# Audio tower on one core: five engine loops written out as 16 chunks in a new order

## The diff under test

The loops on all five engines are gone, and the calls of all 16 chunks stand one by one, in a new order everywhere. The functions that are called stay as they are, except that `size` and `start` no longer have the case of a loop register. `keep_warm(target, n)` issues n products of ones with ones whose result nobody reads; their places and numbers change: 106 of them became 85 in the first part of TensorE's list (the first 20 as before), and 51 became 61 in the last part. No other call is added or removed.

```diff
-    SIZES = [G] * (B // G)
-    STARTS = [c * G for c in range(len(SIZES))]
-    SHIFT = 0
+    SIZES = [G] * 16
+    STARTS = [sum(SIZES[:c]) for c in range(len(SIZES))]
...
-            return SIZES[c] if isinstance(c, int) else G
+            return SIZES[c]
...
-            return STARTS[c] if isinstance(c, int) else c * G + SHIFT
+            return STARTS[c]
```

SyncE's queue, where the loop was and behind it:

```diff
-            with sp.Fori(3, 7) as i:
-                keep_c(i + 3)
-                load(i + 5)
-                cw_in(0, i + 1)
-                cw_in(1, i + 1)
-                cw_in(2, i + 1)
-                cw_in(3, i + 1)
-                store(i)
-                cw_out(i + 2)
-                keep_h2(i + 2)
...
+            cw_out(6)
+            keep_c(8)
+            cw_in(0, 6)
+            cw_in(1, 6)
+            store(4)
+            load(10)
+            keep_h2(6)
+            cw_in(2, 6)
+            load(11)
+            cw_in(3, 6)
+            store(5)
+            keep_c(9)
+            keep_h2(7)
+            cw_out(7)
+            cw_in(0, 7)
+            cw_in(1, 7)
+            cw_in(2, 7)
+            cw_in(3, 7)
+            keep_c(10)
+            cw_out(8)
+            cw_in(0, 8)
+            keep_h2(8)
+            cw_in(1, 8)
+            store(6)
+            cw_in(2, 8)
+            cw_in(3, 8)
             load(12)
-            keep_c(10)
-            cw_in(0, 8)
-            cw_in(1, 8)
-            cw_in(2, 8)
-            store(7)
-            cw_in(3, 8)
-            keep_c(11)
-            keep_h2(9)
             load(13)
             cw_out(9)
+            keep_h2(9)
+            keep_c(11)
             cw_in(0, 9)
```

TensorE's list in the first part:

```diff
-            keep_warm(YB, 9)
+            keep_warm(YB, 7)
+            input_bias()
             time_weights()
-            input_bias()
-            keep_warm(YB, 6)
+            keep_warm(YB, 7)
             turn(0, 0)
-            keep_warm(YB, 5)
+            keep_warm(YB, 7)
+            project_in(0, 0, 0)
             turn_hn(0)
             keep_warm(YB, 2)
+            project_in(0, 1, 0)
             transpose_x(1)
-            project_in(0, 0, 0)
-            keep_warm(YB, 1)
+            keep_warm(YB, 2)
+            project_states(0, 0, 0)
+            project_states(0, 1, 0)
+            project_dt(0, 0, 0)
+            project_dt(0, 1, 0)
             conv(0, 1)
-            project_in(0, 1, 0)
             conv(1, 1)
             conv(2, 1)
-            project_states(0, 0, 0)
-            project_states(0, 1, 0)
+            spread_states(0, 0)
             center(0, 1)
-            project_dt(0, 0, 0)
-            project_dt(0, 1, 0)
-            keep_warm(YB, 18)
-            spread_states(0, 0)
+            keep_warm(YB, 4)
+            project_out(0, 0)
+            keep_warm(YB, 3)
+            center(1, 0)
+            keep_warm(YB, 11)
             turn(0, 1)
```

More of the change, by code:

```diff
@@ L491, in _ @@
-            load(12)
-            keep_c(10)
-            cw_in(0, 8)
-            cw_in(1, 8)
-            cw_in(2, 8)
-            store(7)
-            cw_in(3, 8)
-            keep_c(11)
-            keep_h2(9)
+            cw_in(2, 4)
+            keep_h2(5)
+            keep_c(7)
+            load(8)
+            cw_in(3, 4)
+            cw_out(5)
+            cw_in(0, 5)
+            cw_in(1, 5)
+            cw_in(2, 5)
+            load(9)
+            store(3)
+            cw_in(3, 5)
@@ L527, in _ @@
             cw_in(0, 12)
+            keep_h2(12)
+            store(10)
             cw_in(1, 12)
-            store(10)
+            keep_h2(13)
             cw_in(2, 12)
-            keep_h2(13)
+            store(11)
             cw_in(3, 12)
@@ L692, in _ @@
             yadd(4, 2)
+            residual(4)
             yadd(5, 2)
[L694 to L711, removed]
@@ L712, in _ @@
-            gated(0, 9)
[L713 to L717, removed]
+            yadd(6, 2)
+            gated(1, 4)
+            gated(0, 5)
+            yadd(7, 2)
+            states_lo(0, 5)
+            states_lo(1, 4)
+            yadd(0, 3)
+            ln_rows(0, 6)
+            outer_rows(6)
+            ln_rows(1, 5)
+            ln_rows(2, 4)
+            residual(5)
+            yadd(1, 3)
+            yadd(2, 3)
@@ new lines, in _ @@
+            yadd(3, 3)
+            gated(0, 6)
+            yadd(4, 3)
+            states_lo(0, 6)
+            states_lo(1, 5)
+            gated(1, 5)
+            yadd(5, 3)
+            yadd(6, 3)
+            yadd(7, 3)
+            ln_rows(1, 6)
+            yadd(0, 4)
+            ln_rows(0, 7)
+            ln_rows(2, 5)
+            outer_rows(7)
+            yadd(1, 4)
+            residual(6)
+            yadd(2, 4)
+            yadd(3, 4)
+            yadd(4, 4)
+            gated(0, 7)
@@ new lines, in _ @@
+            yadd(5, 4)
+            states_lo(1, 6)
+            yadd(6, 4)
+            states_lo(0, 7)
+            yadd(7, 4)
+            gated(1, 6)
+            ln_rows(0, 8)
+            yadd(0, 5)
+            outer_rows(8)
+            ln_rows(1, 7)
+            ln_rows(2, 6)
+            yadd(1, 5)
+            yadd(2, 5)
+            yadd(3, 5)
+            yadd(4, 5)
+            gated(1, 7)
+            residual(7)
+            yadd(5, 5)
+            states_lo(0, 8)
+            yadd(6, 5)
@@ L718, in _ @@
+            gated(0, 8)
+            states_lo(1, 7)
+            outer_rows(9)
+            ln_rows(0, 9)
+            yadd(7, 5)
+            ln_rows(1, 8)
+            yadd(0, 6)
+            yadd(1, 6)
+            ln_rows(2, 7)
+            yadd(2, 6)
+            yadd(3, 6)
+            gated(1, 8)
+            yadd(4, 6)
+            states_lo(0, 9)
+            residual(8)
+            yadd(5, 6)
+            states_lo(1, 8)
+            yadd(6, 6)
+            gated(0, 9)
             yadd(7, 6)
@@ L741, in _ @@
             yadd(2, 8)
+            ln_rows(2, 9)
             yadd(3, 8)
-            gated(1, 10)
[L744 to L751, removed]
+            yadd(4, 8)
+            gated(0, 11)
+            yadd(5, 8)
+            states_lo(0, 11)
+            residual(10)
+            states_lo(1, 10)
+            yadd(6, 8)
+            yadd(7, 8)
+            gated(1, 10)
+            ln_rows(0, 12)
             outer_rows(12)
             yadd(0, 9)
-            ln_rows(0, 12)
-            yadd(1, 9)
             ln_rows(1, 11)
             ln_rows(2, 10)
+            yadd(1, 9)
             residual(11)
@@ new lines, in _ @@
+            act.preload_act_table_set("natural_log_exp_and_others")
+            gate_exp(3)
+            act.preload_act_table_set("gelu_and_others")
+            gelu(0, 3)
+            states(1, 4)
+            states(0, 5)
+            head_hi(6)
+            states_hi(1, 4)
+            gelu(1, 3)
+            states_hi(0, 5)
+            weight_rows(3)
+            gelu(2, 3)
+            act.preload_act_table_set("natural_log_exp_and_others")
+            softplus_exp(0, 5)
+            softplus_exp(1, 4)
@@ new lines, in _ @@
+            softplus_ln(0, 5)
+            softplus_ln(1, 4)
+            act.preload_act_table_set("gelu_and_others")
+            gelu(3, 3)
+            head_conv(6)
+            gelu(4, 3)
+            ln_square(0, 6)
+            gelu(5, 3)
+            ln_square(1, 5)
+            ln_square(2, 4)
+            gelu(6, 3)
+            turned(0, 6)
+            gelu(7, 3)
+            to_tokens(2)
+            turned(1, 5)
+            hn_copy(6)
+            turned(2, 4)
+            act.preload_act_table_set("silu_and_others")
@@ new lines, in _ @@
+            silu_x(0, 6)
+            head_hi(7)
+            silu_x(1, 5)
+            silu_gate(0, 6)
+            silu_gate(1, 5)
+            act.preload_act_table_set("gelu_and_others")
+            gelu(0, 4)
+            states(1, 5)
+            states(0, 6)
+            act.preload_act_table_set("natural_log_exp_and_others")
+            gate_exp(4)
+            softplus_exp(0, 6)
+            states_hi(0, 6)
+            states_hi(1, 5)
+            softplus_exp(1, 5)
+            softplus_ln(1, 5)
@@ new lines, in _ @@
+            softplus_ln(0, 6)
+            weight_rows(4)
+            act.preload_act_table_set("gelu_and_others")
+            gelu(1, 4)
+            head_conv(7)
+            gelu(2, 4)
+            ln_square(0, 7)
+            ln_square(1, 6)
+            gelu(3, 4)
+            gelu(4, 4)
+            ln_square(2, 5)
+            gelu(5, 4)
+            gelu(6, 4)
+            turned(1, 6)
+            turned(2, 5)
+            to_tokens(3)
+            turned(0, 7)
+            gelu(7, 4)
@@ new lines, in _ @@
+            act.preload_act_table_set("silu_and_others")
+            silu_x(1, 6)
+            silu_x(0, 7)
+            hn_copy(7)
+            silu_gate(1, 6)
+            silu_gate(0, 7)
+            act.preload_act_table_set("gelu_and_others")
+            gelu(0, 5)
+            states(0, 7)
+            states(1, 6)
```

(390 more changed lines are left out.)

1491 lines of the change are left out of this document (681 added, 810 removed).

## What the kernel has to compute

```python
def reference(x, ...):                                # x: 64 x 250 x 64, float32
    h = _L0_tok_ref(x, w_real, w_imag, phases)        # convolution, 16 taps -> 64 x 235 x 64
    h = h + _L0_attn_ref(_layernorm(h), ...)          # two layers of _ssm_block, sequence length 1
    h = h + _L0_ffn_ref(_layernorm(h), ...)           # 8 experts, the 2 best by softmax weight
    return h

# _ssm_block: layer norm, in-projection to xs and gate, xc = silu(xs * tap + bias),
#   dt = softplus(...), (B, C) = xc @ xw, y = (dt * (B . C) + D) * xc * silu(gate), out-projection, residual
# _L0_ffn_ref, dense over the experts:
    for w1, b1, w2, b2, we in experts:
        acc = acc + we[:, None] * (gelu(xf @ w1 + b1) @ w2 + b2)
```

## Where the time went without the edit

| Quantity | Before |
| --- | --- |
| Median of 3 runs | 738.51 us (738.2 to 738.8) |
| Profiled execution, own time | 741.21 us |
| Profiled execution, span | 739.2 us |
| Mean granted TensorE clock | 0.986 |
| TensorE matmul busy (PE) | 700.7 us, 95% |
| VectorE busy (DVE) | 466.9 us, 63% |
| ScalarE busy (ACT) | 484.8 us, 66% |
| GpSimd busy (POOL) | 391.6 us, 53% |

### Its profile

How to read it: one execution, slowest core, us unless ns; L and a number is a source line. 1 busy time by engine, 2 the same in 40 slices (tenths; PEclk the granted TensorE clock), 3 DMA queues, 4 the chain that set the end, 5 groups by cost and what they waited for, 6 DMA issues and landing times. The chain is left out here.

```text
span 739.2 us, 12383 instructions
## 1 busy us (share of the span) xinstructions
PE 700.7 (95%) x4045; PEld 410.8 (56%) x4045; DVE 466.9 (63%) x884; ACT 484.8 (66%) x589; POOL 391.6 (53%) x295
## 2 busy tenths in 40 slices
PE   8899999989999999999997998999999999999887
PEld 7766664555555555555555554565655555445344
DVE  4452838666767677676755746677785768776432
ACT  1335395848868686858686494776868695858442
POOL 2243525556574647375671834566567646655524
PEclk9999999999999999999999998999999999999999
DMA  5100005031332405060504113142232303151441
GB/s 113 43 0 28 1 16 132 15 108 40 85 77 62 113 17 126 3 146 14 146 13 120 41 48 74 41 121 65 55 81 72 89 14 103 30 134 32 116 98 48
DMA packets 34945, 49.56 MB, mean 67 GB/s; under 512 B 5148, under 2 KB 26576, under 8 KB 34896
## 3 DMA queue, kind: packets, MB, share of 16 engines
q1 hardware_dynamic: 34814, 48.68, 26.2%
q10 hardware_dynamic: 82, 0.26, 0.2%
HBM read 36.86 MB, written 4.33 MB: 56 GB/s over the span
## 5 line engine op out<-in xcount | busy, mean ns | idle before, releaser
L946 ACT ACTIVATE gl<-hid,vcol 128x944 f32<-128x944 f32 x128 | 134.3, 1049 | 92.0 <-PE hid L2307 79.1
L2321 PE MATMUL ysum<-gl,w2s 128*64 128x472 f32 x512 | 132.4, 596 | 17.7 <-DVE ys L1687 17.3
L1687 DVE SCALAR_TENSOR_TENSOR ys<-ysum,vcol,cwb 128x472 f32<-128x472 f32 x128 | 90.2, 705 | 83.2 <-PE ysum L2321 52.6
L624 POOL TENSOR_TENSOR ya<-ys,ya 128x472 f32<-128x472 f32 x96 | 114.9, 1197 | 34.1 <-DVE ys L1687 28.3
L582 POOL TENSOR_TENSOR lnr<-lnve,nhalf 118x8 f32<-118x8 f32 x48 | 79.8, 1667 | 61.4 <-DVE lnve L1544 36.9
L592 POOL TENSOR_TENSOR u<-xc,u 128x944 f32<-128x944 f32 x32 | 70.9, 2218 | 65.0 <-ACT u L906 64.9
L597 POOL TENSOR_TENSOR bcl<-bcp,bch 128x472 fp32r<-128x472 f32 x32 | 40.6, 1271 | 77.8 <-ACT bch L930 77.8
L2307 PE MATMUL hid<-ah,w1h 64*128 64x472 f32 x256 | 60.4, 468 | 2.5 <-ACT gl L946 2.2
L2321 PEld LDWEIGHTS ysum<-gl,w2s 128*64 128x64 f32 x512 | 28.0, 137 | 60.1 <-DVE ys L1687 30.7
L2254 PE MATMUL ring<-xc,wdt 128*128 128x472 f32 x128 | 56.5, 575 | 0.5 <-DVE bcp L1581 0.4
L2248 PE MATMUL ring<-xc,xpw 128*64 128x472 f32 x256 | 56.4, 563 | 0.0
(11 more groups left out here) (215 smaller groups left out, 1445.2 us busy)
## 6 DMA issues: line engine op xcount, KB each, us to landing
cwb<-cw_rows SPq DMA_DIRECT2D x128, 236.0 KB, 5.4
xs<-in_x_dram SPq DMA_DIRECT2D x16, 250.0 KB
cfd<-cf SPq DMA_DIRECT2D x16, 236.0 KB, 2.6
h2d<-h SPq DMA_DIRECT2D x16, 236.0 KB, 2.4
out_dram<-acc SPq DMA_DIRECT2D x16, 234.0 KB
w1f<-in_L_ffn_W_dram SPq DMA_DIRECT2D x2, 256.0 KB
cw_rows<-cwT SPq DMA_DIRECT2D x16, 29.5 KB, 1.6
cwb<-in_L_tok_w_real_dram SPq DMA_DIRECT2D x1, 256.0 KB, 3.9
```

What stands on the lines that cost most here:

```text
L624: pool.tensor_tensor(dst[:, 0:w], ys[e % NYS][:, 0:w], src[:, 0:w], ALU.add)\
L946: act.activation(both(gl[e % NGL], c), pair(hid, c), ACT.Gelu, bias=b1c[:, e:e + 1]).then_inc(gelu_done, 2)
L1687: dve.scalar_tensor_tensor(ys[e % NYS][:, 0:w], YB[:, 0:w], b2c[:, e:e + 1], cwb[:, e, 0:w], ALU.add, ALU.mult)\
L2321: mm = pe.matmul(YB[rows(p), 0:width(c)], w2s[:, e, :], gl[e % NGL][:, half(p, c)], start=True, stop=True)
```

## Measured

New time over old: 0.9833, so faster.

| | Before | After |
| --- | --- | --- |
| Median | 738.65 us (738.2 to 739.01) | 725.47 us (724.6 to 727.47) |
| Ratio to the kernel before, 95% interval | | 0.9833 (0.9806 to 0.986) |
| Profiled execution, own time | 741.21 us | 724.60 us |
| Span | 739.2 us | 722.6 us |
| Mean granted TensorE clock | 0.986 | 0.998 |

The change takes 13.2 us off the median. The profiled executions are 16.6 us apart: the one of before (741.21 us) is slower than all four runs behind the median of 738.65 us, and the one of after is the fastest of its four; the other three had a mean clock of 0.991 or 0.992.

A forecast was written before the change was run, and what follows sets the result against it. The prediction took TensorE to bound the kernel. Its terms were 738.5 - 12 (loop end) - 5 (fill) = 721.5 us, plus 1.5 us for small new holes: 723 us, range 708 to 738 us.

The forecast's parts named there:

- The steady stretch stays as it is: From 230 to 395 us TensorE is busy for 164.05 of 165.00 us, about 40 us a chunk; that work stays.
- 12 us come back where the loop ended: Between 395 and 455 us, 8.5 us of TensorE idle time and about 4.8 us of lost clock; about 12 us back.
- Its mechanism, spread copies queued behind three other transfers: After the loop, spread copies start 2.58 us behind the gating weights, 1.56 us where they follow directly; VectorE, then TensorE, waits.
- 21 fewer fillers in the fill are worth 5 us, if the chain there is that much shorter: In the fill, fillers behind the first 20 shrink from 86 (22.6 us) to 65: about 5 us if the chain shortens.
- Nothing for the loops themselves: Loops on all five engines: the forecast's sum held no term for removing them.
- 1.5 us of small new holes: Added to the sum of 721.5 us for small new holes, no place named: 1.5 us.
- No gain in the drain: In the drain fillers grow by 10, in holes that wait anyway; no gain counted.
- The rival, a slower end by three stalls at chunks 6, 9 and 10 for late copies: Late spread copies at chunks 6, 9 and 10: three stalls of about 6.5 us each, about 746 us; slower 0.18.

## Looking back

### Why the prediction was right in its time and wrong in its parts

The main cause of the 13.2 us is the new order of the fill, the first 100 us, in which chunk 0 runs ahead of the others up to its gating weights. With only that order taken over, and otherwise the old order with its loops written out, the kernel took 0.9858 of the time before (0.9815 to 0.9901), against 0.9947 (0.9915 to 0.9978) with the loops written out alone. With everything taken over but that order, it took 0.9979 (0.9954 to 1.0005), against 0.9833 (0.9806 to 0.986) with all of it. The first pair makes the fill worth 0.9%, 6.6 us of the 738.65 us, and the second 1.5%, 10.8 us; the second is too much, since that kernel also lost some 2.7 us where its old and its new lists join (an estimate from the times of the stores). Behind the fill comes the writing out of the loops, about 3.9 us by its ratio. The order of the other chunks is worth too little to be measured.

In the two traces TensorE's time up to the store of chunk 0's gating weights divides like this. Fillers are the products of ones that nobody reads. (The columns: us, TensorE's busy us, weight loads, VectorE, ScalarE, GpSimd, clock, DMA share, GB/s; the second and third rows hold the fillers alone, with TensorE's busy us and weight loads, clock, DMA share and GB/s.)

```profile
0.00:108.46 108.46, 99.56 (x607) 73.41 (x608) 53.38 (x110) 48.43 (x65) 36.42 (x42) 1.00 0.13 32
0.00:108.46 108.46, 29.88 (x212) 27.71 (x212) 1.00 0.13 32
0.00:100.01 100.01, 24.12 (x170) 21.98 (x170) 1.00 0.14 39
```

The first two rows are before, the third is after, where TensorE was busy for 92.72 us in all. So of the 8.45 us between them 5.8 us are fillers (4.9 us of these behind the first 20), 1.6 us are idle time, and 1.1 us come from a small difference in the real products done by then. The clock is 1.00 in both.

Why the fill needs fewer of them shows in TensorE's timeline. `head` from `xh` and `xl` is the convolution of chunk 1, `ring` from `xc,xpw` are chunk 0's state products, `ring` from `dt,ow` its out-projection, and `ysum` from `ones` are fillers (start us, duration us, group, idle before and who ended it). This is the old order, from the kernel with its loops written out and nothing else:

```profile
30.84 2.24 PE L2490 MATMUL head<-xh,cwh 128*128 128x472 f32 x9
...
33.85 2.25 PE L2490 MATMUL head<-xh,cwl 128*128 128x472 f32 x9
35.94 2.11 PE L2490 MATMUL head<-xl,cwh 128*128 128x472 f32 x9
37.98 1.80 PE L2532 MATMUL ring<-xc,xpw 128*64 128x472 f32 x8
...
42.27 4.18 PE L2435 MATMUL ysum<-ones 128*128 128x128 f32 x36
...
50.63 1.01 PE L2553 MATMUL ring<-dt,ow 128*64 128x472 f32 x4 [0.70 <-DVE dt L1784]
```

and this the kernel after:

```profile
32.75 1.80 PE L2530 MATMUL ring<-xc,xpw 128*64 128x472 f32 x8 [0.20 <-ACT u L981]
34.49 1.95 PE L2536 MATMUL ring<-xc,wdt 128*128 128x472 f32 x4
35.91 2.50 PE L2488 MATMUL head<-xh,cwh 128*128 128x472 f32 x9
38.25 2.13 PE L2488 MATMUL head<-xh,cwl 128*128 128x472 f32 x9
40.22 2.14 PE L2488 MATMUL head<-xl,cwh 128*128 128x472 f32 x9
42.28 0.49 PE L2544 MATMUL ring<-bch,onesr 64*128 64x472 f32 x2
...
45.59 1.01 PE L2551 MATMUL ring<-dt,ow 128*64 128x472 f32 x4 [0.56 <-DVE dt L1782]
```

The old order puts the convolution of chunk 1 (27 products, some 6.5 us) ahead of chunk 0's state products, and then covers chunk 0's wait for ScalarE and VectorE with 18 products of ones, 4.18 us. The new order sends chunk 0 on first and puts that convolution into the wait. Chunk 0's first layer reaches its out-projection at 45.59 instead of 50.63 us. Real work has taken the place of fillers, which is why 21 of them could go. This is read from the two timelines; the lists of the other engines changed in the fill too, and no run moved that one convolution alone.

Point by point:

- *The steady stretch stays as it is.* Right for the sum, not in detail. TensorE's idle time from 110 to 680 us was 18.77 us before and 19.95 us after; holes went at one place and came at others.
- *12 us come back where the loop ended.* This step failed. That stretch did become 12.1 us shorter between the stores of chunks 7 and 9. But the stores elsewhere came further apart: from chunk 0 to chunk 7 it took 286.90 us, against 282.81 us in the old order with its loops written out, and from chunk 9 to chunk 13 163.15 against 158.50 us. From chunk 0 to chunk 13 the new order took 532.33 us and that old order 534.35 us, so that 2.0 us are left in these two traces. With the old fill kept, all the rest of the change, loops and all, came to 0.9979 of the time before (0.9954 to 1.0005), no difference that can be measured.
- *Its mechanism, spread copies queued behind three other transfers.* Half right. With the copies put first in the old order VectorE's wait for them vanished, but TensorE then waited 13.0 us in two holes for `cf`, the copy of a convolution's result that ScalarE could not yet overwrite, and the kernel took 1.0024 of the time before. Eleven transfers wanted to go at that point and filled the DMA engines; in the two orders tried, their order among themselves only chose which engine would wait.
- *21 fewer fillers in the fill are worth 5 us, if the chain there is that much shorter.* The place was right, the condition held, and the size was a little too small: 22.6 us of fillers became 17.7 us, and the fill as a whole is worth about 6.6 us. But the prediction did not say what would make the chain shorter, and fewer fillers do not: taking 21 out of the old fill gave 0.9997 of the time before. The fillers were a sign of waiting, not its cause; the order was.
- *Nothing for the loops themselves.* A term left out: written out alone they gave 0.9947. In the traces some 0.6 us show in each of the first two looped chunks (39.89 and 40.01 us with the loops, 39.3 and 39.4 us without); in the next two the times without loops differ from run to run and hide it. Where inside an iteration it goes was not found.
- *1.5 us of small new holes.* Of the right kind and too small: TensorE's idle time between 230 and 395 us rose by 4.8 us.
- *No gain in the drain.* Nearly right: 91.65 us became 90.26 us.
- *The rival, a slower end by three stalls at chunks 6, 9 and 10 for late copies.* Holes came in that region, but not of that kind: from 310 to 560 us, where these chunks scale their experts' outputs, VectorE shows no wait for the copies in the trace after.

So 723 us against 725.47 us measured rests on an overrated term of 12 us, an underrated one of 5 us, and one that was missing; that they nearly cancel is luck. The time alone would have passed for a proof of the wrong part.

The fillers earn their place by the clock. With the new order and all fillers but the first 20 left out, the granted clock of the fill was 0.85 instead of 1.00, its real products took 82.74 instead of 68.60 us, and the kernel took 0.9967 of the time before. No wait of TensorE in that fill was longer than 2.8 us; the stops are short, and there are many. The Trainium skill, page "TensorE: Matmul & The Clock Gate", section "Loop structure matters more than you think", states that TensorE goes cold, which is its lower clock, when a long wait for a transfer stands between every two matmuls, and calls it good to let matmuls stay back to back. This fill agrees in direction; its waits are shorter, and for other engines rather than for transfers.

### What to carry to other kernels

A stretch that becomes shorter in a new trace is not yet a gain: follow milestones to the end, and swap stretch by stretch between the old and the new order, both ways, before you name the cause, and look whether the join itself makes a wait. In a fill where one chunk runs alone, send that chunk's next products ahead of the work of later chunks, and let that work cover its waits; filler products are for what is left, and their number shows where to look. Where several transfers crowd one point, moving some ahead can just move the hole; the order with the smaller holes here issued two of them earlier.

### What the runs showed of the hardware that was not expected

- Products that nobody reads were worth 1.3% of the kernel: 0.9967 of the time before without them against 0.9833 with them. In the traces 10.6 of the 13.6 us between the two spans lie in the first 110 us, where the granted clock was 0.85 instead of 1.00.
- A cut in fillers saved nothing and cost clock: with 18 cut to 8 at one place the time to the next real product stayed 5.06 us, and the six fillers behind it took 2.67 instead of 1.51 us, at a granted clock of 0.63 instead of 1.00.
- Loops on five engines cost about 0.5% (0.9947 with them written out and nothing else) in a kernel whose TensorE was busy for 159.79 of 160.74 us in the looped stretch; no row shows where that time went.
